# GpSimd's wide elementwise instructions written as pieces of 128 columns

## What was changed

Every GpSimd `tensor_tensor` of 512 or 1,024 columns becomes a row of instructions of 128 columns over the same data, in the same order. The semaphore is raised by the last piece. The small instructions on 2 or 4 columns stay.

```diff
+            def in_pieces(out, a, b, op):
+
+                for lo in range(0, out.shape[-1], P):
+                    cols = slice(lo, lo + P)
+                    last = g.tensor_tensor(out[:, cols], a[:, cols], b[:, cols], op)
+                return last
...
 # split_key_weights, four times 512 columns
-                    g.tensor_tensor(kl[:, cols], key_stage[:, cols], kh[:, cols].bitcast(f32),
-                                    ALU.subtract).then_inc(key_w_lo_ready, 1)
+                    in_pieces(kl[:, cols], key_stage[:, cols], kh[:, cols].bitcast(f32),
+                              ALU.subtract).then_inc(key_w_lo_ready, 1)
...
 # split_value_weights, four times 512 columns
-                    g.tensor_tensor(vl[:, cols], val_stage[:, cols], vh[:, cols].bitcast(f32),
-                                    ALU.subtract).then_inc(val_lo_ready, 1)
+                    in_pieces(vl[:, cols], val_stage[:, cols], vh[:, cols].bitcast(f32),
+                              ALU.subtract).then_inc(val_lo_ready, 1)
...
 # split_shared
-                g.tensor_tensor(lo, sig_f[rows, s, :], hi.bitcast(f32), ALU.subtract).then_inc(shared_inner_lo_ready, 1)
+                in_pieces(lo, sig_f[rows, s, :], hi.bitcast(f32), ALU.subtract).then_inc(shared_inner_lo_ready, 1)
...
 # r_over_b, twice 512 columns for each sequence
-                    g.tensor_tensor(e2_inv[:, k, :], e2_inv[:, k, :], sig_r[:, k, :], ALU.mult).then_inc(gain_ready, 1)
+                    in_pieces(e2_inv[:, k, :], e2_inv[:, k, :], sig_r[:, k, :], ALU.mult).then_inc(gain_ready, 1)
...
 # add_x1, 1,024 columns
-                g.tensor_tensor(X2[:, b], X1[:, b], X2[:, b], ALU.add).then_inc(x12_ready, 1)
+                in_pieces(X2[:, b].rearrange("p t h -> p (t h)"), X1[:, b].rearrange("p t h -> p (t h)"),
+                          X2[:, b].rearrange("p t h -> p (t h)"), ALU.add).then_inc(x12_ready, 1)
```

More of the change, by code:

```diff
@@ L415, in split_kv_weights @@
                     pool.wait_ge(kv_w_hi_ready, w + 1)
-                    g.tensor_tensor(kv_lo[:, w].rearrange("p k m -> p (k m)"), kv_stage[:, w * KH * H:(w + 1) * KH * H],
-                                    kv_hi[:, w].rearrange("p k m -> p (k m)").bitcast(f32),
-                                    ALU.subtract).then_inc(kv_w_lo_ready, 1)
+                    in_pieces(kv_lo[:, w].rearrange("p k m -> p (k m)"), kv_stage[:, w * KH * H:(w + 1) * KH * H],
+                              kv_hi[:, w].rearrange("p k m -> p (k m)").bitcast(f32),
+                              ALU.subtract).then_inc(kv_w_lo_ready, 1)
             def split_shared(j, s):
@@ L450, in add_channel_mix @@
                     pool.wait_ge(x12_ready, b + 1)
-                    g.tensor_tensor(pair_of(X[:, b], q), pair_of(sig_cr, q), pair_of(X2[:, b], q),
-                                    ALU.add).then_inc(chan_done, 1)
+                    in_pieces(pair_of(X[:, b], q), pair_of(sig_cr, q), pair_of(X2[:, b], q),
+                              ALU.add).then_inc(chan_done, 1)
             g.memset(minus_half[:, :], -0.5).then_inc(half_ready, 1)
@@ L469, in _ @@
             pool.wait_ge(shared_down_hi_ready, 1)
-            g.tensor_tensor(shared_down_lo[:].rearrange("p s h -> p (s h)"), shared_down,
-                            shared_down_hi[:].rearrange("p s h -> p (s h)").bitcast(f32),
-                            ALU.subtract).then_inc(shared_down_lo_ready, 1)
+            in_pieces(shared_down_lo[:].rearrange("p s h -> p (s h)"), shared_down,
+                      shared_down_hi[:].rearrange("p s h -> p (s h)").bitcast(f32),
+                      ALU.subtract).then_inc(shared_down_lo_ready, 1)
             split_key_weights()
```

## The program it belongs to

```python
x = x + 0.5 * ffn(layernorm(x))   # shared expert + 8 routed experts, top 2 of a softmax
x = x + attn(layernorm(x))        # LN, time shift, r/k/v products, wkv, output product,
                                  # LN, time shift, silu(kk) @ Wval.T, gated by a sigmoid
x = x + 0.5 * ffn(layernorm(x))

def ffn(x):
    flat = x.reshape(-1, H)
    shared = (sigmoid(flat @ shared_gate.T) * (flat @ shared_up.T)) @ shared_down.T
    comb = top2(softmax(flat @ router_w.T))            # N x 8
    he = sigmoid(xb @ wg) * (xb @ wu)                  # bf16, per expert
    return x + shared + (comb[:, :, None] * (he @ wd)).sum(1)

def wkv(k, v):                   # one step without history
    ww = first + k; p = max(-1e38, ww)
    return (exp(-1e38 - p) * 0 + exp(ww - p) * v) / (exp(-1e38 - p) * 0 + exp(ww - p))
```

## Where the time went without the edit

| | before |
|---|---|
| span, profiled execution | 216.1 us |
| TensorE busy | 191.4 us (89%) |
| VectorE busy | 169.5 us (78%) |
| ScalarE busy | 119.3 us (55%) |
| GpSimd busy, instructions | 59.3 us (27%), 89 |
| share of the chain that ended last: TensorE, VectorE, GpSimd, ScalarE | 51%, 14%, 8%, 7% |
| mean granted TensorE clock | 0.976 |

### Profiler output for the unedited kernel

The page is one execution under the profiler, slowest core; times in us unless marked ns, Lnnn a source line. Parts: engine busy times, 40 slices in busy tenths (PEclk is TensorE's granted clock), DMA queues, the critical chain, the costliest instruction groups (busy, mean ns, idle before and its releaser), DMA issues.

```text
span 216.1 us, 3044 instructions
## 1 busy us (share of the span) xinstructions
PE 191.4 (89%) x1023; PEld 133.4 (62%) x1030; DVE 169.5 (78%) x336; ACT 119.3 (55%) x213; POOL 59.3 (27%) x89
## 2 busy tenths in 40 slices
PE   7589197997789989999999999999998699999993
PEld 2245153783435658888757798898984245873572
DVE  3689966998699998969987899576869977958921
ACT  2569169851658960345497454347954597328400
POOL 3829500079800402143004020445026800000000
PEclk9999859999699999999999999999999999999999
DMA  6997290000000000000000000000000000011002
GB/s 180 287 299 164 44 390 5 3 0 0 5 0 0 0 0 5 0 0 0 0 3 0 0 0 3 0 2 5 0 0 0 0 0 3 0 49 49 3 26 72
DMA packets 4479, 8.62 MB, mean 40 GB/s; under 512 B 624, under 2 KB 2800, under 8 KB 4208
## 3 DMA queue, kind: packets, MB, share of 16 engines
q1 hardware_dynamic: 3312, 6.16, 7.9%
q0 software_dynamic: 720, 2.16, 5.2%
q10 hardware_dynamic: 432, 0.11, 0.2%
HBM read 9.55 MB, written 1.05 MB: 49 GB/s over the span
## 4 chain that ended last, share of the span: by engine, by line
PE 51%; issue 16%; DVE 14%; POOL 8%; ACT 7%; DMA 1%; DVEq 0%; POOLq 0%; ACTq 0%
PE bank L1293 13%; PE bank L1304 7%; PE bank L1345 7%; PE bank L1421 7%; PE bank L1341 4%; PE bank L1378 3%; PE bank L1363 3%; PE bank L1390 3%; DVE inner L901 3%; POOL val_lo L410 3%; PE bank L1265 2%; POOL key_lo L402 2%; DVE silu_lo L1043 1%; DMA X<-in_x 1%; ACT sig_bf L580 1%
## 5 line engine op out<-in xcount | busy, mean ns | idle before, releaser
L1304 PE MATMUL bank<-actT_bf,expert_gu 128*128 128x512 bf16 x169 | 44.6, 399 | 7.1 <-DVE inner L901 3.1
L901 DVE TENSOR_TENSOR inner<-sig_bf,bank 128x512 bf16<-128x512 bf16 x44 | 29.5, 683 | 10.4 <-ACT sig_bf L580 8.8
L1304 PEld LDWEIGHTS bank<-actT_bf,expert_gu 128*128 128x128 bf16 x176 | 15.8, 102 | 32.0 <-DVE inner L901 10.7
L580 ACT ACTIVATE sig_bf<-bank 128x512 bf16<-128x512 f32 x44 | 25.9, 595 | 12.5 <-PE bank L1304 9.4
L1345 PE MATMUL bank<-expert_down,inner 128*128 128x256 bf16 x176 | 22.3, 274 | 0.4 <-DVE inner L924 0.4
L373 POOL TENSOR_TENSOR rstd<-var_eps,minus_half 128x2 f32<-128x2 f32 x16 | 12.0, 748 | 37.5 <-DVE var_eps L824 28.4
L1345 PEld LDWEIGHTS bank<-expert_down,inner 128*128 128x128 bf16 x176 | 15.7, 98 | 4.6 <-DVE inner L924 0.9
L1421 PE MATMUL bank<-val_hi,silu_hi 128*128 128x256 f32 x64 | 18.2, 284 | 0.0
L1421 PE MATMUL bank<-val_lo,silu_hi 128*128 128x256 f32 x64 | 17.9, 280 | 0.0
L1421 PE MATMUL bank<-val_hi,silu_lo 128*128 128x256 f32 x64 | 17.9, 280 | 0.0
L1034 DVE TENSOR_TENSOR inner<-inner,bank 128x512 f32<-128x512 f32 x16 | 10.4, 683 | 7.2 <-ACT inner L654 7.2
(11 more groups left out here) (136 smaller groups left out, 443.3 us busy)
## 6 DMA issues: line engine op xcount, KB each, us to landing
expert_gu<-in_expert_gu POOLq DMA_DIRECT2D x3, 384.0 KB, 7.2
mixed<-in_key SPq DMA_DIRECT2D x1, 1024.0 KB, 8.1
mixed<-in_val SPq DMA_DIRECT2D x1, 1024.0 KB, 4.9
result<-X SPq DMA_DIRECT2D x4, 256.0 KB, 2.1
expert_down<-in_expert_down POOLq DMA_DIRECT2D x1, 704.0 KB, 11.4
X<-in_x SPq DMA_DIRECT2D x2, 256.0 KB, 3.3
X<-in_x SPq DMA_DIRECT2D x1, 512.0 KB, 8.2
ww_rel<-in_rkv SPq DMA_DIRECT2D x1, 512.0 KB, 6.7
```

The lines of the kernel that those rows point to most:

```text
L580: a(sig_bf[:, n % 2, :], ring_bank(n, 0)[:, :], ACT.Sigmoid).then_inc(act_read_ring, 1)
L901: v.tensor_tensor(inner[:, c, :], sig_bf[:, n % 2, :], ring_bank(n, 1)[:, :], ALU.mult).then_inc(dve_read_ring, 1)
L1304: last = mm(ring_bank(n, side)[:, :], expert_gu[:, c, side, k, :], actT_bf[:, j % 2, k, :], start=(k == 0), stop=(k == KH - 1))
```

## On the chip

The kernel now needs 0.7% more time.

The kernel takes 219.36 us with the change, against 218.03 us for the kernel before beside it (medians of 20 runs each). The ratio is 1.007, with a 95% interval of 1.0044 to 1.0097: slower by 1.5 us, between 1.0 and 2.1. The profiled execution took 219.1 us, with a span of 217.3 us.

A forecast was written before the change was run, and what follows sets the result against it. TensorE was taken as busy for most of the span, GpSimd counting only where something waits for it. 3.0 + 1.8 - 1.9 - 0.5 - 1.2 = +1.2 us gave 219.2 us, between 215.8 and 221.8.

The forecast's parts named there:

- r times the inverse exponent: Ahead of the output product, once per sequence, two instructions each: about 0.9 us later twice, 1.8 us in all.
- The price of a piece: GpSimd's wide instructions: 2.2 ns a column plus 0.16 us each; 128 columns 0.44 us, 512 columns about 0.5 us more.
- The list ahead of the layernorm: GpSimd's six low-part instructions ahead of the second block's first layernorm, 0.5 us more each: delay of about 3.0 us.
- VectorE's early release: During the key weights' split, three VectorE routing steps released by shorter pieces: saves about 1.9 us.
- The clock behind that idle time: Granted clock that falls behind TensorE's 4.95 us idle time for the routing result: saves some 0.5 us more.
- The smaller repayments: Shorter blocking of the time shift's difference and of the last routing: saves perhaps 1.2 us.
- The strongest way to the other side: VectorE freed at every piece, early idle below 2 us: saves 5 us, about 215.5; faster by over 1% had chance 0.2.

The follow-up runs named there:

- the remaining parts alone: Only k/v and shared-down weights' low parts, third block's first shared low parts and both residual additions cut, against the kernel before: 217.38 us against 218.02.

## Afterwards

### Why the prediction was right, and which of its terms were off

It was forecast that writing the wide instructions as pieces makes the kernel a little slower, 219.2 us, and it took 219.36. **The main cause of the outcome is GpSimd's price for an instruction, about 0.16 us, paid where a wait for the end of GpSimd's work lies on the path, and in good part repaid by VectorE, which is held up for shorter times.** Between the two profiles the payments come to 4.65 us: 2.53 for the list ahead of the second block's first layernorm (GpSimd works in program order, so the layernorm's inverse deviation waits behind the low parts listed ahead of it), 0.35 and 0.93 for r times the inverse exponent, 0.28 for the first residual addition, and 0.56 for the last layernorm's second half. VectorE's repayments come to 3.49 us: 2.35 at the first routing and 1.14 at the third block's. That is +1.16 us, and each of these rows came back within 0.1 us in the profile of a kernel with that part of the change alone.

The mechanism forecast was the one seen. That the sum met the measured time this closely is partly luck: the terms were off by up to 1 us both ways, two payments were not in it, and what TensorE's clock adds or takes differs between profiles of unedited stretches by as much as the whole change.

As whole kernels, the list's pieces alone took 221.31 us against 217.87 (+3.7 us, interval 2.5 to 4.9, from four executions; in the profile 1.75 of it stood ahead of every edited instruction), and the key weights' pieces alone 215.94 us (-1.6 us, interval -2.4 to -0.8).

- **The price of a piece** was read from two widths, 1,287 ns for 512 columns and 2,415 ns for 1,024, as 2.2 ns a column and about 0.16 us for each instruction, 0.44 us for 128 columns. Sixteen pieces of the value weights' low parts took 7.37 us, 0.46 each, so a set of 512 columns grew by 0.4 to 0.6 us where about 0.5 was forecast. This held. The Trainium skill, "GPSIMD Engine Reference", section "3.1 Elementwise — side-by-side cycle accounting", gives about 2.6 cycles an element for a two-input elementwise instruction, and its section "1. Specifications" a clock of 1.2 GHz; by that page the estimate is 2.17 ns a column. The trace agrees: (2,415 - 1,287) / 512 = 2.20 ns.
- **The list ahead of the layernorm** was put at 3.0 us and grew by 2.53 (8.34 to 10.87), all of which delayed TensorE's transposes. The r product behind them came another 0.53 us later, with a granted clock of 0.57 instead of 0.79 from 54 to 62 us. That this is the list's doing, whose longer run leaves TensorE idle for 3.57 us, is not shown. With r times the inverse exponent alone in pieces, and with the remaining parts alone, the list was as before and the idle time 1.51 us, and yet the clock there was 0.57 and 0.58 and the stretch from the long run of transposes to the r product took the same 7.18 us. It took 6.30 us at a clock of 1.00 in two other kernels with the list as before. So the term was too large by 0.5 us as far as shown.
- **r times the inverse exponent** was put at 1.8 us, 0.9 for each sequence. Each pair grew by about 1.3 us; the first output product came 0.35 us later by it, the second 0.93, 1.28 us in all. For the first sequence the term was too large. With this part alone the kernel took 218.85 us against 217.87 (+1.6 us, interval 0.9 to 2.4).
- **VectorE's early release** was put at 1.9 us and the routing came 2.35 us sooner. Three routing steps of 1.27, 1.42 and 1.30 us became 0.46, 0.61 and 0.49 us; TensorE's idle time for them fell from 4.95 to 2.61 us. The sign that GpSimd's instruction, and not the step's own work, had set their length: `pair` took 0.43 us when GpSimd was idle. The Trainium skill, "SBUF — State Buffer", section "Who interferes with whom", has the rule: a VectorE instruction with two SBUF inputs and a GpSimd instruction that reads SBUF exclude each other for a whole instruction, while a `tensor_reduce` doesn't contend. The trace agrees on both: `pair`, `beats` and `weight` read SBUF twice and shrank, and the reduction `rank` took 0.42 us in the midst of the pieces, as it does elsewhere.
- **The clock behind that idle time** was put at 0.5 us and was too small. It was 0.71 from 27 to 36 us before and 1.00 after; filling the same idle time with unused products, and nothing else, gave 216.76 us against 217.87 (-0.7 us, interval -1.4 to 0.0). Between the two profiles the stretch from the spread of the routing weights to the value weights' rounding became 1.51 us shorter; against the mean of the four profiles with the key weights' instructions whole and the idle time unfilled it is about 0.9 us.
- **The smaller repayments** were put at 1.2 us: shorter blocking of the time shift's difference and of the last routing. The first gave nothing: the step shrank from 1.53 to 0.72 us, but the stretch that holds it took 7.18 us with a step of 1.54 us and a clock of 0.57 (r times the inverse exponent alone) and 7.18 us with a step of 0.72 us and a clock of 0.58 (the remaining parts alone). The routing of the third block gave 1.14 us: a step of 1.13 us became 0.38 and the weighting behind it 0.80 instead of 1.19. The forecast had no term for two payments, the last layernorm's second half behind two instructions in pieces (0.56 us) and the first residual addition (0.28). With these remaining parts alone the kernel took 217.38 us against 218.02 (-0.9 us, interval -1.7 to -0.2).
- **The strongest way to the other side** was that the early release would save 5 us and end at 215.5. TensorE's idle time fell to 2.61 us, not below 2. The early gain came near it, 3.86 us in the two profiles, and with only the key weights in pieces the kernel did end at 215.94. The other parts of the change took it back.

What stays open is the clock's share: the two profiles, without the 1.02 us by which the one of after is late before any wide GpSimd instruction, leave +0.2 us for the change, or about +0.8 if the mean of the four profiles stands in for the long clock fall of the one before. The measured times say +1.5 (1.0 to 2.1). The difference is of the size by which runs of one kernel differ (216.2 to 220.3 us before), and no run settled it.

### What to carry to other kernels

Here GpSimd's instructions that read SBUF were time slices for VectorE's steps with two SBUF inputs. Shorten such an instruction where such a step waits behind it on the path, as at the key weights (1.42 to 0.61 us for a step), and leave it whole where its own end is awaited, as in the list ahead of the layernorm (+2.5 us). Price the pieces from two widths of the same instruction, and count them only up to the wait that ends last. An idle stretch of TensorE can cost more than its length. Behind the 4.95 to 5.13 us ahead of the routing weights the granted clock from 27 to 36 us was 0.71 to 0.83, and behind 2.61 us or less it was 1.00, with the stretch that follows shorter by about 1 us; so a term for the clock belongs in the sum where an idle stretch shrinks. Where one grew, no run showed such a cost.

### What was not expected

From 8 to 16 us the granted clock was 0.79 in three of the seven profiles (the change, the key split alone, the list alone) and 1.00 in the other four; the first routing maxima then stood at 17.7 to 18.4 us instead of 16.7 to 17.0. TensorE had just done its 14 warm-up products and had stood idle in parts between 6 and 10 us in all seven. No wide GpSimd instruction had run by then, and two of the kernels with the full clock had pieces too, so the change is an unlikely cause; what decides it was not found. It puts the first routing 1.0 to 1.8 us behind that of the profile before, as much as the whole change is worth. Nor was it found what sets the clock behind the second block's layernorm: with the list as before and 1.5 us of idle time it was 0.57, 0.58, 0.79, 1.00 and 1.00 in five profiles.

GpSimd is held up as well. The four pieces of a shared inner result's low part took 1.70 us at 49.11 us, 0.42 us each, and four such pieces took 2.31 us at 168.16 us, where VectorE's last routing steps with two SBUF inputs, of 0.41 and 0.80 us, ran among them. So the price of a piece seems to rise where VectorE's steps slip in between; no run was made for it alone.
